# Last layer's attention: the output bias added by GpSimd to the residual stream, and the residual's addition between the two dampings

### What does this kernel compute?

```python
def ttt_filter(scores):
    int_scores = (jnp.abs(scores) * PHI_INT).astype(jnp.int32)
    mod9 = int_scores % 9
    chaos = (mod9 == 0) | (mod9 == 3) | (mod9 == 6)
    return scores * jnp.where(chaos, PHI_INV, 1.0)
def qrt_damping(x):
    return jnp.sin(C1 * x) * jnp.exp(-(x * x) / PHI) + jnp.cos(C2 * x)
q, k, v = (split_heads(x @ W + b) for W, b in ...)        # 8 heads of 64
scores = jnp.einsum('bhqd,bhkd->bhqk', q, k) / jnp.float32(math.sqrt(D_K))
attn = jax.nn.softmax(ttt_filter(scores), axis=-1)
attn = attn * qrt_damping(attn)
ctx = jnp.einsum('bhqk,bhkd->bhqd', attn, v)
return ctx.transpose(0, 2, 1, 3).reshape(B, S, 512) @ Wo + bo
...
h = h + _L3_attn_ref(_layernorm(h, axis=-1), ...)
```

### What was edited?

The bias matmuls of the output are gone; the output's first matmul starts the accumulation. The bias is now loaded to all 124 partitions, and GpSimd adds it to the pair's part of h behind each fetch. VectorE's addition of the output waits for that as well, and stands between the dampings of the two batches of a pair, no longer ahead of both. The last step gets one more wait on TensorE, for the output bank to be taken.

```diff
--- before.py
+++ after.py
@@ -1246,8 +1246,7 @@
         ps = lambda n, shape: ctx.enter_context(nc.psum_tensor(f"{name}_{n}", shape, F32))
         wqkv = sb("wqkv", [65, 3 * NL])
         wo = sb("wo", [128, 4, D])
-        bo = sb("bo", [1, D])
-        ones = sb("ones", [1, NT])
+        bo = sb("bo", [NT, D])
         halfpi = sb("halfpi", [NT, 1])
         xg = sb("xg", [NT, 4, D])
         xT = sb("xT", [65, 4 * NT])
@@ -1270,8 +1269,8 @@
             sem(n) for n in ("xg_ready", "x_turned", "x_taken", "qk_made", "qk_taken", "v_made", "v_taken"))
         scores_made, folded, filtered, exp_done, normed, falloff_ready, waves_ready, damped = (
             sem(n) for n in ("scores_made", "folded", "filtered", "exp_done", "normed", "falloff_ready", "waves_ready", "damped"))
-        pT_made, pT_taken, o_made, o_taken, y_made, y_taken = (
-            sem(n) for n in ("pT_made", "pT_taken", "o_made", "o_taken", "y_made", "y_taken"))
+        pT_made, pT_taken, o_made, o_taken, y_made, y_taken, biased = (
+            sem(n) for n in ("pT_made", "pT_taken", "o_made", "o_taken", "y_made", "y_taken", "biased"))
         filter_own, norm_own, damp_own, act_own = (sem(n) for n in ("filter_own", "norm_own", "damp_own", "act_own"))
         sem.start()
         block = ctx.enter_context(nc.Block())
@@ -1294,31 +1293,39 @@
         def _(sp):
             sp.dma_start(wqkv[:, :], aps[f"{name}_wqkv"]).then_inc(loaded, 16)
             sp.dma_start(wo[:, :, :], aps[f"{name}_wo"].rearrange("(j p) n -> p j n", p=128)).then_inc(loaded, 16)
-            sp.dma_start(bo[:, :], aps[f"{name}_bo"]).then_inc(loaded, 16)
+            sp.dma_start(bo[:, :], aps[f"{name}_bo"].partition_broadcast(NT)).then_inc(loaded, 16)
 
         @block.gpsimd
         def _(pool):
             nc.gpsimd.memset(xT[D:D + 1, :], 1.0).then_inc(set_up, 1)
-            nc.gpsimd.memset(ones[:, :], 1.0).then_inc(set_up, 1)
+            pool.wait_ge(set_up, START + 1)
+            nc.gpsimd.memset(halfpi[:, :], math.pi / 2).then_inc(set_up, 1)
             pool.wait_ge(set_up, START + 2)
-            nc.gpsimd.memset(halfpi[:, :], math.pi / 2).then_inc(set_up, 1)
-            pool.wait_ge(set_up, START + 3)
+            pool.wait_ge(loaded, 48)
 
             def fetch(p, u):
                 nc.gpsimd.tensor_copy(xg[:, 2 * u:2 * u + 2, :], core.xn[:, bass.ds(p * 2, 2), :]).then_inc(xg_ready, 1)
 
+            def add_bias(p):
+                hp = core.h[:, bass.ds(p * 2, 2), :]
+                pool.wait_ge(xg_ready, START + p + 1)
+                nc.gpsimd.tensor_tensor(hp, hp, bc(bo[:, :], 2, 1), ALU.add).then_inc(biased, 1)
+                pool.wait_ge(biased, START + p + 1)
+
             fetch(0, 0)
-            pool.wait_ge(xg_ready, START + 1)
+            add_bias(0)
             fetch(1, 1)
+            add_bias(1)
             with pool.Fori(1, PAIRS // 2) as i:
                 for u in range(2):
                     pool.wait_ge(x_turned, START + i * 2 + u - 1)
                     fetch(i * 2 + u, u)
+                    add_bias(i * 2 + u)
 
         @block.tensor
         def _(pe):
             pe.wait_ge(loaded, 48)
-            pe.wait_ge(set_up, START + 3)
+            pe.wait_ge(set_up, START + 2)
 
             def step(p, u, back, this, next, after, drained):
                 o = 1 - u
@@ -1367,6 +1374,8 @@
                 if back:
                     if this:
                         pe.wait_ge(v_taken, upto(p, 1))
+                    else:
+                        pe.wait_ge(y_taken, START + p - 1)
                     weigh(0, bB)
                     turn(1)
                     if after:
@@ -1408,9 +1417,8 @@
                     pe.wait_ge(o_taken, upto(p - 1))
                     for s in range(2):
                         to = bB[0:NT, s * D:(s + 1) * D]
-                        nc.tensor.matmul(to, ones[:, :], bo[:, :], start=True, stop=False)
                         for j in range(4):
-                            mm = nc.tensor.matmul(to, oT[:, s, j, :], wo[:, j, :], start=False, stop=(j == 3))
+                            mm = nc.tensor.matmul(to, oT[:, s, j, :], wo[:, j, :], start=(j == 0), stop=(j == 3))
                     mm.then_inc(y_made, 1)
                 if after:
                     scores(1)
@@ -1419,7 +1427,7 @@
 
         @block.scalar
         def _(act):
-            act.wait_ge(set_up, START + 3)
+            act.wait_ge(set_up, START + 2)
 
             def step(p, u, back, this, next, after, drained):
                 o = 1 - u
@@ -1549,6 +1557,7 @@
                     assert own_done.n == 8
 
                 def residual():
+                    dve.wait_ge(biased, START + p)
                     dve.wait_ge(y_made, START + p)
                     hp = core.h[:, bass.ds((p - 1) * 2, 2), :]
                     nc.vector.tensor_tensor(hp, hp, bB[0:NT, 0:2 * D].rearrange("p (s f) -> p s f", s=2),
@@ -1557,6 +1566,8 @@
                 def damp():
                     own_done = InOrder(dve, damp_own, p * 4)
                     for s in range(2):
+                        if s and back:
+                            residual()
                         k = 2 * u + s
                         f, w, l, pr = fold[:, k, :], work[:, k, :], low[:, k, :], probs[:, k, :]
                         dve.wait_ge(waves_ready, upto(p, s))
@@ -1569,10 +1580,10 @@
                     normalize()
                 if next:
                     filter_scores()
-                if back:
-                    residual()
                 if this:
                     damp()
+                elif back:
+                    residual()
 
             steps(dve, step)
```

### Where does the old version spend its time?

One profiled execution on the slowest core, in us unless ns is written; L12 is line 12 of the kernel. 1 busy time (PEld: TensorE's weight loads), 2 busy tenths in 40 slices (PEclk: granted clock), 3 DMA queues, 4 the chain that ended last, 5 costly groups with the idle time before them and its releaser, 6 DMA issues. The chain is left out here.

```text
span 8436.0 us, 89417 instructions
## 1 busy us (share of the span) xinstructions
PE 6034.0 (72%) x27970; PEld 4444.7 (53%) x27970; DVE 5035.8 (60%) x10589; ACT 3635.5 (43%) x9925; POOL 1180.8 (14%) x1228
## 2 busy tenths in 40 slices
PE   6888888888778886074999609365677768887456
PEld 5666666766555665062666407233444446665233
DVE  7999999999523334015333501323788878778646
ACT  4565556555433332011222202244666658887100
POOL 0000000000000001760000277000000000000475
PEclk6555566555555555555555555555788755555555
DMA  1000000000000001140000115000000000000022
GB/s 24 1 1 1 1 1 1 1 1 1 1 1 0 0 0 33 21 134 8 0 0 0 42 28 152 29 0 0 4 1 1 1 3 0 0 0 0 27 63 81
DMA packets 161168, 139.80 MB, mean 17 GB/s; under 512 B 95663, under 2 KB 140402, under 8 KB 158926
## 3 DMA queue, kind: packets, MB, share of 16 engines
q1 hardware_dynamic: 130990, 110.86, 4.7%
q0 software_dynamic: 29856, 25.02, 1.4%
HBM read 94.20 MB, written 41.11 MB: 16 GB/s over the span
## 5 line engine op out<-in xcount | busy, mean ns | idle before, releaser
L2854 PE MATMUL L0t_bW<-L0t_w,L0t_hidden 128*124 128x64 f32 (+1 forms) x2560 | 519.8, 385 | 120.5 <-ACT L0t_hidden L2899 120.5
L2854 PEld LDWEIGHTS L0t_bW<-L0t_w,L0t_hidden 128*124 128x124 f32 x2560 | 479.4, 289 | 185.0 <-ACT L0t_hidden L2899 132.6
L2889 ACT ACTIVATE L0t_qk<-L0t_bP,L0t_inv 124x128 f32<-124x128 f32 x640 | 241.5, 378 | 271.7 <-PE L0t_bP L2802 271.3
L2411 ACT ACTIVATE L2f_probs<-L2f_probs,L2f_negmax 124x124 f32<-124x124 f32 x1024 | 316.5, 389 | 95.0 <-DVE L2f_negmax L2488 94.6
L3157 POOL MEMSET L0z_xT<- 1x496 f32 x2 | 1.0, 506 | 2229.2 <-POOLq L60 2229.1
L360 ACT ACTIVATE L1a_probs<-L1a_bS,L1a_negmax 124x124 f32<-124x124 f32 x512 | 178.4, 372 | 288.8 <-DVE L1a_negmax L395 288.8
L3022 DVE TENSOR_REDUCE L0t_score<-L0t_prod 124x4 f32<-124x64 f32 (+9 forms) x640 | 289.6, 512 | 2.2
L2732 DVE TENSOR_TENSOR L0t_prod<-L0t_v,L0t_e 124x64 f32<-124x64 f32 (+9 forms) x640 | 286.2, 520 | 3.5 <-ACT L0t_e L2944 3.5
L2727 DVE TENSOR_TENSOR L0t_prod<-L0t_qk 124x64 f32<-124x64 f32 (+9 forms) x640 | 284.2, 517 | 2.2
L3035 DVE TENSOR_REDUCE L0t_o<-L0t_prod 124x64 f32<-124x64 f32 (+9 forms) x640 | 278.3, 508 | 0.1
L2321 PE MATMUL L2f_bP<-ident,L2f_probs 124*124 124x124 f32 x1024 | 170.2, 309 | 133.1 <-ACT L2f_probsT L2416 93.0
(11 more groups left out here) (805 smaller groups left out, 16497.2 us busy)
## 6 DMA issues: line engine op xcount, KB each, us to landing
L1f_w<-in_L1f_w SPq DMA_DIRECT2D x188, 128.0 KB, 2.1
L3f_w<-in_L3f_w SPq DMA_DIRECT2D x93, 195.0 KB
L0f_w<-in_L0f_w SPq DMA_DIRECT2D x140, 128.0 KB, 2.1
L1f_sorted<-L1f_zeros SPq DMA_DIRECT2D x4, 1527.5 KB, 10.8
L1f_xs<-L1f_sorted SPq DMA_DIRECT2D x47, 130.0 KB, 2.5
L0f_sorted<-L0f_zeros SPq DMA_DIRECT2D x4, 1137.5 KB, 8.6
L0f_xs<-L0f_sorted SPq DMA_DIRECT2D x35, 130.0 KB, 2.6
L0t_frames<-in_L0t_frames SPq DMA_DIRECT2D x8, 532.0 KB, 13.7
```

The lines of the kernel that those rows point to most:

```text
L2411: ins = nc.scalar.activation(p, p, ACT.Exp, bias=negmax[:, s % 2, n, e:e + 1])
L2854: mm = nc.tensor.matmul(region(k), hidden[:, k % 2, m, cols(k // 2)], w2[:, m, 0:width(k)], start=False, stop=(m == 1), skip_group_check=True)
```

### How long did it take before?

| what | before |
|---|---|
| median of 3 runs | 8461.62 us (8446.87 to 8464.28) |
| profiled execution: its own time, its span | 8437.8 us, 8436.0 us |
| granted TensorE clock, mean of the span | 0.565 |
| steady part of the stage, 840 us from 6900 to 7740 | PE 717.29, DVE 673.11, ACT 682.14, POOL 28.46 us busy; clock 0.55 |
| this stage's first load and last residual | 6805.5 us and 7814.5 us |

### What happened to the run time?

The kernel needs nearly the same time, 0.47% less.

| what | before | after |
|---|---|---|
| median | 8460.38 us (7 runs, 8446.87 to 8464.28) | 8419.91 us (7 runs, 8403.5 to 8426.35) |
| ratio, 95% interval | | 0.9953 (0.9943 to 0.9962) |
| span of the profiled execution | 8436.0 us | 8410.4 us |
| the stage, first load to end of last residual | 1009.3 us (6805.5 to 7814.8) | 971.1 us (6819.4 to 7790.5) |

The account below looks back on a forecast made before the run. The prediction took TensorE's stretch from scores to next transposes as the bound, then ScalarE once its 1.07 us wait is gone. 8461.6 us less 32 us over 30 steady pairs gave 8430 us, between 8412 and 8450 us.

Parts of the forecast that it names:

- What bounds the stage: Last layer's attention: TensorE and ScalarE alternate in the lead, VectorE has time over, ScalarE waits 1.07 us for transposes.
- The saving on TensorE: TensorE's stretch from scores to next transposes: without four bias matmuls, the transposes come about 1.2 us earlier per pair.
- The saving on ScalarE: ScalarE's wait for the next transposes: it can use only 1.07 us per pair, 32 us over 30 steady pairs.
- ScalarE as the new bound: Same stretch after the change: ScalarE, busy from before the falloff on, becomes the bound once its 1.07 us is used.
- The order on VectorE counts nothing: VectorE in the loop: earlier damping frees it some 3.6 us sooner, but no other engine's row waits; counted as nothing.
- The way to a slower kernel: Transposes held by VectorE's hand-over, fewer fast clock stretches: 0.5 us lost per pair, 8477 us; chance of slower 0.04.
- the additions fall into its idle time: GpSimd's additions fit its idle 30 us of a pair; they may slow VectorE, which has 5.75 us to spare.
- The ends: Start and end of the stage: about 1 us lost waiting for loads, about 1 us of bias matmuls gone.
- The other half of the prediction's way to a slower kernel: TensorE's granted clock, 0.55 on average, gives fewer fast stretches once the rhythm shifts; no separate size given.

### Why was the prediction right in its cause and short in its size?

The main cause: the four bias matmuls of a pair stood in TensorE's stretch from the scores to the next transposes, on the path that ScalarE waited for. Without them, and with the old order on VectorE put back, the kernel took 8414.44 us, 0.9959 (0.9945 to 0.9973) of the 8449.57 us that the kernel before took when run beside it; with the new order alone, and the bias matmuls kept, it took 8450.57 us, 1.0004 (0.9993 to 1.0014). The whole change took 0.9953 (0.9943 to 0.9962) of its own kernel before, 40 us less. A pair without stretches at the upper clock, measured between two of ScalarE's copies of the turned x, fell from 31.24 to 30.00 us.

- **What bounds the stage.** It was said that VectorE has time over, and that ScalarE waits 1.07 us in each pair for TensorE's transposes. Right: that wait is gone in the kernel after. From 6900 to 7700 us ScalarE waited 60.8 us in 52 times for transposes before, two in a pair, and waits 30.8 us in 27 times now, one in a pair.
- **The saving on TensorE.** Said: about 1.2 us a pair. Measured: the way from the first scores to the first transposes fell from 12.35 to 10.96 us, 1.39 us. The distance of 0.59 us from bias to output matmuls did not show the whole price: the eight output records of a batch took 1.85 us from their start to the next bias matmul, and all sixteen take 3.50 us now that they stand together, 0.20 us less than twice 1.85.
- **The saving on ScalarE, the term that was mis-sized.** Said: 1.07 us a pair, 32 us over 30 pairs. Measured in pairs wholly at the lower clock: 31.24 us before, 30.00 us after, so 1.24 us, 37 us over 30 pairs. (The traces have 28 steady pairs, from the fourth copy of the turned x to the last; over these it is 35 us.) The prediction read ScalarE as free at start plus duration of its last copy. It is free earlier: the copy that now follows starts 0.48 us behind the start of that 0.58 us copy, not 0.58. And the two copies of the values stood 0.53 us apart before and 0.47 us now. Before, the second began at 7229.69, right when TensorE's values for it ended (7227.74 + 1.92 = 7229.66), so it had been waiting a little too, with no bracket on its row; now they end 1.37 us ahead of it (7260.58, the copy at 7261.95). 1.07 + 0.10 + 0.06 gives the 1.24 us within rounding.
- **ScalarE as the new bound.** Said, and it held: with half of the output matmuls left out the same stretch of TensorE lost another 1.65 us and the pair stayed at 30.08 us; the kernel took 8416.41 us, 0.9966 (0.9952 to 0.998) of the 8449.57 us of the kernel before, no better than the change's ratio.
- **The order on VectorE counts nothing.** It held, both ways round: alone it left the pair at 31.24 us, and undoing it left the pair at 29.99 us. VectorE does reach its second damping 3.8 us sooner in a pair (said: 3.6 us sooner), and no engine makes use of it. A wait of 5.75 us vanished from the residual and came back as one of 4.55 us for the falloff. The way to a slower kernel that the prediction named, transposes held by VectorE's hand-over, is not there: even with the old order the first batch was damped 0.5 us before TensorE loaded the weights for it.
- **GpSimd.** Said: the additions fall into its idle time. They do; without them (and without the bias in the result) the pair at the lower clock is 30.0 us and the kernel took 8407.53 us, 0.9955 (0.9941 to 0.9969) of the 8449.57 us before.
- **The ends.** Said: about 1 us lost at the start, 1 us won at the end. From the first load to the second copy of the turned x it is 17.5 us before and 18.4 us after, 0.9 us lost. From the last copy of the turned x to the end of the last residual it is 91.0 us before and 89.9 us after, 1.1 us won in one trace each; no run separates the bias matmuls' part of that from the clock's.
- **The clock.** The other half of the prediction's way to a slower kernel was fewer stretches at the upper clock; its sum has no term for more of them. The profiled execution of after had rather more of them: against pairs all at the lower clock it won 17.6 us in 26 pairs where before won 11.5 us. Ahead of the steady pairs it was the other way: from the second to the third copy of the turned x before took 15.16 us at a granted clock of 0.73, and after 17.75 us at 0.60. What this adds to the gain as a rule stays open: the stage took 964.2, 974.5 and 979.2 us in one profiled execution each of three other kernels without the bias matmuls (no addition on GpSimd, the old order, half of the output matmuls), though their pairs at 0.50 agree within 0.1 us, and 971.1 us in that of the change. Pairs of about 26.9 us make most of that difference: there are five, two, none and three of them. The two kernels that kept the bias matmuls have none; one trace each does not show whether that is a rule.

The predicted 8430 us was 10 us above the measured 8419.91 us: some 5 us of that are ScalarE's term, and 1.2 us are the median of the kernel before, 8461.62 us when the forecast was made and 8460.38 us beside the result. The rest is not told apart: it is less than the ratio's interval leaves open (a gain between 32 and 48 us), and the clock's part lies in it. That the forecast came within 10 us is thus in part luck: it has no term for the clock's gain, and in the four kernels without the bias matmuls the stage's length differed by 15 us.

### What carries over to other kernels?

In this stage two engines hand the lead to and fro, and work taken off one was worth the idle time of the other behind it and no more; a further 1.65 us taken off TensorE was worth nothing. In another kernel of this kind, look for that idle time first. A long wait on an engine that nobody waits for (5.75 us a pair on VectorE) was no gain to be had: moving it changed which row shows it. Compare single periods at the same granted clock, where 1.24 us stands out although executions of one kernel differ by some 20 us, and take an engine's free time from the distance of the starts of its back-to-back rows, not from start plus duration.

### What did the runs show of the hardware?

**GpSimd beside VectorE.** The first addition, which ran while VectorE was idle, took 0.45 us and the fetch before it 0.29 us (the first two lines below). In the loop the addition took 1.34 us in the median, and 0.71 us in the kernel with VectorE's old order. VectorE's scaling of the probabilities took up to 0.82 us beside it; elsewhere, and always in the loop of the kernel without the additions, it took 0.68 us. The two further listings, of the kernel after, give the duration in ns: minimum, median and maximum.

```profile
6824.28 0.29 POOL L1307 COPY L3a_xg<-xn 124x128 f32<-124x128 f32 x1 [4.19 <-DMA L3a_bo<-in_L3a_bo]
6824.65 0.45 POOL L1312 TENSOR_TENSOR h<-h,L3a_bo 124x128 f32<-124x128 f32 x1
```

```profile
L1312 POOL TENSOR_TENSOR h<-h,L3a_bo x32: 452/1338/1343, 6824.6 to 7642.5; 124x128 f32 x30, 124x128 f32<-124x128 f32 x2
```

```profile
L1536 DVE TENSOR_SCALAR L3a_fold<-L3a_probs x64: 676/678/817, 6851.8 to 7759.7; 124x992 f32<-124x992 f32 x64
```

By the Trainium skill, SBUF — State Buffer, section "SBUF: two separate sides", GpSimd and VectorE share one pair of ports; a VectorE instruction in a two-port mode, or with two inputs in SBUF against a GpSimd instruction that reads SBUF, contends for it, and the one that comes first holds it for its whole instruction while the other stands still. The trace agrees as far as both become longer; that the ports are the cause is not shown by a run here. The price to VectorE is up to 0.14 us a pair (0.82 less 0.68), beside 3.8 us of idle time ahead of the first damping (103.0 us in 27).

**The clock in a stage of small matmuls.** In pairs in which TensorE was busy for 26.39 of 30.00 us the granted clock was 0.50 throughout, also over the 10.96 us from scores to transposes, in which the profile shows TensorE busy without a break; in others of the same work it was 0.62 and 0.68, and these took 29.2 and 26.9 us. The upper level appeared in different pairs in every trace, and the stages of the four kernels without the bias matmuls, with pairs at 0.50 alike within 0.1 us, differed by up to 15 us (964.2 to 979.2 us). By the Trainium skill, TensorE: Matmul & The Clock Gate, section "What's actually happening", the array's clock is at the lower level when TensorE is idle and at the upper when it is busy. The trace agrees on the two levels (the 16 records of one batch's scores took 2.02 us at 7217.10 and 1.13 us at 6827.78 in the kernel before), but not on what goes with them: whole pairs like the one named stayed at the lower level while TensorE was busy by the profile. The measurement decides, so 31.24 and 30.00 us, the pairs at the lower level, are what this explanation goes by.
